# A quantised convolution run two images ahead, and the last two images interleaved

**Profiler page.** The page is one execution under the profiler, slowest core; times in us unless marked ns, Lnnn a source line. Parts: engine busy times, 40 slices in busy tenths (PEclk is TensorE's granted clock), DMA queues, the critical chain, the costliest instruction groups (busy, mean ns, idle before and its releaser), DMA issues.

```text
span 406.7 us, 11776 instructions
## 1 busy us (share of the span) xinstructions
PE 311.2 (77%) x5344; PEld 127.9 (31%) x5344; DVE 304.6 (75%) x446; ACT 230.4 (57%) x239; POOL 106.7 (26%) x184
## 2 busy tenths in 40 slices
PE   0000100658999999999999999999999999997970
PEld 0000100526343334334333433333343334333520
DVE  3829899694487789769887977897697889557144
ACT  1089995444162774485476618645853775285434
POOL 0289867106030303302130313033020400100000
PEclk9999999997999999999999999999999999998995
DMA  7999400000000031005001300400050022005005
GB/s 268 406 421 432 171 1 1 2 0 2 3 2 3 2 156 56 2 3 208 2 3 79 132 2 2 180 32 2 3 208 3 2 105 106 2 3 209 2 2 206
DMA packets 4178, 34.79 MB, mean 86 GB/s; under 512 B 608, under 2 KB 768, under 8 KB 1280
## 3 DMA queue, kind: packets, MB, share of 16 engines
q1 hardware_dynamic: 4128, 34.04, 20.5%
HBM read 17.26 MB, written 16.78 MB: 84 GB/s over the span
## 4 chain that ended last, share of the span: by engine, by line
PE 52%; DVE 36%; POOL 4%; issue 2%; DMA 2%; ACT 1%; SPq 0%; DVEq 0%; POOLq 0%
PE ring L818 36%; DVE bn_c L688 10%; PE ring L870 8%; DVE amax L620 7%; DVE xs L705 7%; DVE qpad L665 4%; PE ring L824 3%; DMA xs<-w_dram 2%; PE ring L777 2%; POOL apad L485 2%; PE gathered_in L770 2%; DVE own_stat_c L695 1%; DVE bn_x L678 1%; DVE xs L672 1%; DVE bn_x L598 1%
## 5 line engine op out<-in xcount | busy, mean ns | idle before, releaser
L688 DVE BATCH_NORM_STATS2 bn_c<-ring 128x6 f32<-128x512 f32 x128 | 82.6, 687 | 59.6 <-PE ring L824 59.6
L338 ACT COPY apad<-ring 128x1024 f32<-128x1024 f32 x32 | 32.2, 1006 | 62.6 <-DVE bn_c L688 62.6
L818 PE MATMUL ring<-hpad,own 64*32 64x512 f32 x512 | 67.1, 592 | 0.0
L824 PE MATMUL ring<-apad,own 64*32 64x512 f32 x512 | 67.1, 592 | 0.0
L818 PE MATMUL ring<-apad,own 64*32 64x512 f32 x512 | 66.9, 592 | 0.0
L824 PE MATMUL ring<-hpad,own 64*32 64x512 f32 x512 | 66.9, 592 | 0.0
L824 PE MATMUL ring<-apad,side 64*32 64x512 f32 x512 | 66.6, 587 | 0.0
L818 PE MATMUL ring<-hpad,vert 64*32 64x512 f32 x512 | 66.6, 587 | 0.0
L818 PE MATMUL ring<-apad,vert 64*32 64x512 f32 x512 | 66.4, 587 | 0.0
L824 PE MATMUL ring<-hpad,side 64*32 64x512 f32 x512 | 66.3, 587 | 0.0
L338 ACT COPY hpad<-ring 128x1024 f32<-128x1024 f32 x32 | 32.5, 1016 | 35.0 <-DVE bn_c L688 34.4
(11 more groups left out here) (109 smaller groups left out, 476.5 us busy)
## 6 DMA issues: line engine op xcount, KB each, us to landing
xs<-x_dram SPq DMA_DIRECT2D x8, 2048.0 KB, 9.8
out_dram<-xs SPq DMA_DIRECT2D x14, 1024.0 KB, 3.9
out_dram<-xs SPq DMA_DIRECT2D x4, 512.0 KB, 2.9
xs<-w_dram SPq DMA_DIRECT2D x1, 288.0 KB, 9.8
const<-const_dram SPq DMA_DIRECT2D x1, 146.0 KB, 2.4
xs<-w_dram SPq DMA_DIRECT2D x1, 36.0 KB, 1.6
bias<-bias_dram SPq DMA_DIRECT2D x1, 0.5 KB, 2.2
```

Of the source, the lines that this page charges most:

```text
L338: nc.scalar.copy(unit_of(tile, u), grid(slot(FIRST[v] + u))).then_inc(taken[v], 1)
L688: ins = nc.vector.bn_stats(bn[s][:, u * UBANKS + h, :], ring[:, (FIRST[v] + u) % SLOTS, h, :])
L818: nc.tensor.matmul(bank_out(u, v, hp, C * (2 * px + py), C), wv[q0:q0 + 64, v - 1, px, py, :], window(tile, u * UBANKS + hp, dy, 0, q0, 64 ...
L824: ins = nc.tensor.matmul(bank_out(u, v, hx, C * (2 * px + py), C), ws[q0:q0 + 64, v - 1, px, py, :], window(tile, u * UBANKS + hx, 0, dx, ...
```

**Timings so far.**

| What | Value |
| --- | --- |
| time, median of 3 runs | 409.96 us (408.22 to 411.0) |
| the profiled execution's own time | 408.46 us |
| its span in the profile | 406.7 us |
| PE busy | 311.2 us (77%) |
| DVE busy | 304.6 us (75%) |
| ACT busy | 230.4 us (57%) |
| POOL busy | 106.7 us (26%) |
| granted TensorE clock, mean | 0.976 |
| DVE conv statistics, L688, 128x512 | 687 ns each, 128 |
| DVE x1 residual, L672, 128x1024 | 1276 ns each, 32 |
| DVE x1 statistics, L678, 128x512 | 677 ns each, 64 |
| DVE rounding, L665, 128x1024 | 1086 ns each, 32 |
| DVE output residual, L705, 128x1024 | 1272 ns each, 32 |
| ACT normalisation into `apad`, L349 | 1235 ns each, 32 |

**Computes.**

```python
x = x + _L0_conv_ref(_gn(x), w0, b0)        # conv0
x = x + _L1_conv_ref(_gn(x), w1, w2)        # conv1, conv2
# _L0_conv_ref: input and weights quantised with one scale for the whole tensor,
#   q = clip(round(t * 127 / max|t|)); 3x3 conv of the q, times sx*sw/127^2, plus bias
# _L1_conv_ref: h = lrelu(instnorm(conv3x3(image, w1)))
#               return lrelu(instnorm(conv3x3(h, w2)))
# instnorm: mean and variance over the pixels of one channel of one image; lrelu slope 0.2
```

**Patch.** Conv0 of images 0 and 1 run back to back, and period t then runs conv1 of t, conv0 of t+2 and conv2 of t. Image 1 is quantised by GpSimd alone, in three passes, into a tile of its own (`q_one`, in the space of `apad[1]`, with the intermediate in `hpad`). The last two images run as conv1 of 6, conv1 of 7, conv2 of 6, conv2 of 7, where the h of image 7 lies in `h_last`, in the space of images 0 and 1 in `xs`, stored by then. The two `keep_clock` calls outside the first phase are gone; scale and shift have two columns, one for even and one for odd images.

```diff
+        q_one = apad[1][:]...bitcast(F16)[:, 0:PAD * PAD]...
+        h_last = xs[:, 0:PAD * PAD].rearrange("p (r c) -> p r c", c=PAD)
...
-        FIRST = {1: 0, 0: UNITS, 2: 2 * UNITS}
+        ORDER = [(0, 0), (0, 1)]
+        for t in range(B - 2):
+            ORDER += [(1, t), (0, t + 2), (2, t)]
+        ORDER += [(1, B - 2), (1, B - 1), (2, B - 2), (2, B - 1)]
+        def place(v, b, u):
+            return UNITS * ORDER.index((v, b)) + u
...
 # ScalarE
+            def last_periods():
+                t, z = B - 2, B - 1
+                take(2, t - 1, 3, apad[(t - 1) % 2])
+                norm_out(t - 1, 0)
+                take(1, t, 0, hpad)
+                norm_out(t - 1, 1)
+                norm_out(t - 1, 2)
+                take(1, t, 1, hpad)
+                norm_out(t - 1, 3)
+                take(1, t, 2, hpad)
+                make_a(z, 0)
+                make_a(z, 1)
+                take(1, t, 3, hpad)
+                make_a(z, 2)
+                make_a(z, 3)
+                for n in range(4):
+                    make_h(t, n)
+                for u in range(UNITS):
+                    take(1, z, u, h_last)
+                take(2, t, 0, apad[t % 2])
+                for n in range(4):
+                    make_h(z, n)
+                take(2, t, 1, apad[t % 2])
+                take(2, t, 2, apad[t % 2])
+                take(2, t, 3, apad[t % 2])
+                norm_out(t, 0)
...
+            for n in range(4):
+                make_a(0, n)
+            for t in range(B - 2):
                 period(t)
+            last_periods()
...
 # GpSimd
+            def quantise_one(n):
+                r0, r1 = EDGES[n:n + 2]
+                rows = flat(hpad)[:, r0 * BLK:r1 * BLK]
+                nc.gpsimd.tensor_scalar(rows, xs_rows(1, r0, r1), q_scale[:, 1:2], q_shift[:, 1:2], ALU.mult, ALU.add
+                                        ).then_inc(q_one_step, 1)
+                pool.wait_ge(q_one_step, 2 * n + 1)
+                nc.gpsimd.tensor_scalar(rows, rows, 1.0, ROUND, ALU.mult, ALU.add).then_inc(q_one_step, 1)
+                pool.wait_ge(q_one_step, 2 * n + 2)
+                nc.gpsimd.tensor_scalar(rows_of(q_one, r0, r1), grid(rows), 1.0, -ROUND, ALU.mult, ALU.add
+                                        ).then_inc(q_one_ready, 1)
             pool.wait_ge(max_done, B + 1)
+            zero_border(q_one)
+            pool.wait_ge(quant_known, 1)
+            for n in range(4):
+                quantise_one(n)
+            zero_border(apad[0]).then_inc(pads_zero, 1)
+            pool.wait_ge(q_one_ready, 4)
+            zero_border(hpad).then_inc(pads_zero, 1)
...
+            norm_x1(0)
+            quant_pieces(2, 0)
+            quant_pieces(2, 2)
+            pool.wait_ge(conv_done[0], UNITS * 2)
+            zero_border(apad[1]).then_inc(pads_zero, 1)
+            norm_x1(1)
...
 # VectorE
             for n in range(4):
                 rounded(0, n)
+            x1_unit(0, 0)
+            x1_unit(0, 1)
+            x1_stats(0, 0)
+            x1_unit(0, 2)
+            x1_unit(0, 3)
+            x1_stats(0, 1)
+            x1_stats(0, 2)
+            x1_stats(0, 3)
+            spread_stats("x1", 0)
+            group_moments("x1", 0)
+            for u in range(UNITS):
+                x1_unit(1, u)
+            for u in range(UNITS):
+                x1_stats(1, u)
+            spread_stats("x1", 1)
+            for n in range(4):
+                rounded(2, n)
+            for t in range(B - 2):
                 period(t)
+            last_periods()
...
 # TensorE
-            period(-1)
+            for u in range(UNITS):
+                conv0_pair(0, u)
+            conv0_pair(1, 0)
+            conv0_pair(1, 1)
+            conv0_pair(1, 2)
+            gather("x1", 0)
+            conv0_pair(1, 3)
             pe.wait_ge(weights12_ready, 1)
-            for t in range(B + 1):
-                period(t)
+            for t in range(B - 2):
+                conv(1, t, gather_early=("c2", t - 1) if t >= 1 else None, gather_late=("x1", 1) if t == 0 else None)
+                conv0_pair(t + 2, 0)
+                conv0_pair(t + 2, 1, gather_after=("c1", t))
+                conv0_pair(t + 2, 2)
+                conv0_pair(t + 2, 3)
+                conv(2, t, gather_late=("x1", t + 2))
+            conv(1, B - 2, gather_early=("c2", B - 3))
+            conv(1, B - 1, gather_early=("c1", B - 2))
+            conv(2, B - 2, gather_early=("c1", B - 1))
+            conv(2, B - 1, gather_early=("c2", B - 2))
+            gather("c2", B - 1)
```

More of the change, by code:

```diff
@@ L206, in conv_block_kernel @@
         out_ready = sem("out_ready")
+        q_one_step = sem("q_one_step")
+        q_one_ready = sem("q_one_ready")
+        h_last_zero = sem("h_last_zero")
+        stored_first = sem("stored_first")
         stored = sem("stored")
@@ L226, in flat, with param @@
             return tile[:].rearrange("p r c -> p (r c)")[:, 0:COLS]
-        def slot(n):
-            return ring[:, n % SLOTS, :, :].rearrange("p b c -> p (b c)")
+        def param(ap, b):
+            return ap[:, b % 2:b % 2 + 1]
         gn_tiles = [apad[0], apad[1], hpad]
@@ L238, in conv_block_kernel, with ring_of, slot, h_tile @@
         gn_cut = COLS // 2
-        FIRST = {1: 0, 0: UNITS, 2: 2 * UNITS}
+        ORDER = [(0, 0), (0, 1)]
[4 more added lines that the diff above has]
+            return UNITS * ORDER.index((v, b)) + u
+        def ring_of(v, b, u):
+            return ring[:, place(v, b, u) % SLOTS, :, :]
+        def slot(v, b, u):
+            return ring_of(v, b, u).rearrange("p b c -> p (b c)")
+        def h_tile(t):
+            return h_last if t == B - 1 else hpad
         block = ctx.enter_context(nc.Block())
@@ L337, in take @@
                 act.wait_ge(counted[v], UNITS * t + u + 1)
-                nc.scalar.copy(unit_of(tile, u), grid(slot(FIRST[v] + u))).then_inc(taken[v], 1)
+                if v == 1 and u == 0 and t == 0:
+                    act.wait_ge(pads_zero, 2)
+                if v == 1 and u == 0 and t == B - 1:
+                    act.wait_ge(h_last_zero, 1)
+                nc.scalar.copy(unit_of(tile, u), grid(slot(v, t, u))).then_inc(taken[v], 1)
             def make_a(b, n):
@@ L357, in make_h @@
                     act.wait_ge(taken[1], UNITS * (t + 1))
-                rows = rows_of(hpad, r0, r1)
-                nc.scalar.activation(rows, rows, ACT.Prelu, bias=shift["c1"][:], scale=scale["c1"][:],
+                rows = rows_of(h_tile(t), r0, r1)
+                nc.scalar.activation(rows, rows, ACT.Prelu, bias=param(shift["c1"], t), scale=param(scale["c1"], t),
                                      alpha=SLOPE).then_inc(h_ready, 1)
@@ L367, in norm_out @@
                 rows = unit_of(apad[t % 2], u)
-                nc.scalar.activation(rows, rows, ACT.Prelu, bias=shift["c2"][:], scale=scale["c2"][:],
+                nc.scalar.activation(rows, rows, ACT.Prelu, bias=param(shift["c2"], t), scale=param(scale["c2"], t),
                                      alpha=SLOPE).then_inc(out_norm, 1)
             def period(t):
-                before, now, after = t >= 1, 0 <= t < B, t + 1 < B
+                before = t >= 1
                 if before:
@@ L395, in period @@
[L395 to L399, removed]
+                take(1, t, 2, hpad)
[4 more added lines that the diff above has]
+                take(2, t, 1, apad[t % 2])
+                make_a(t + 1, 0)
+                make_a(t + 1, 1)
+                take(2, t, 2, apad[t % 2])
@@ new lines, in period @@
+                make_a(t + 1, 2)
+                make_a(t + 1, 3)
+            def last_periods():
+                t, z = B - 2, B - 1
+                take(2, t - 1, 3, apad[(t - 1) % 2])
+                norm_out(t - 1, 0)
+                take(1, t, 0, hpad)
+                norm_out(t - 1, 1)
+                norm_out(t - 1, 2)
+                take(1, t, 1, hpad)
+                norm_out(t - 1, 3)
+                take(1, t, 2, hpad)
+                make_a(z, 0)
+                make_a(z, 1)
+                take(1, t, 3, hpad)
+                make_a(z, 2)
+                make_a(z, 3)
+                for n in range(4):
+                    make_h(t, n)
+                for u in range(UNITS):
+                    take(1, z, u, h_last)
+                take(2, t, 0, apad[t % 2])
+                for n in range(4):
+                    make_h(z, n)
+                take(2, t, 1, apad[t % 2])
+                take(2, t, 2, apad[t % 2])
+                take(2, t, 3, apad[t % 2])
+                norm_out(t, 0)
+                take(2, z, 0, apad[z % 2])
+                norm_out(t, 1)
+                norm_out(t, 2)
+                take(2, z, 1, apad[z % 2])
+                norm_out(t, 3)
+                take(2, z, 2, apad[z % 2])
+                take(2, z, 3, apad[z % 2])
+                for u in range(UNITS):
+                    norm_out(z, u)
@@ L500, in _, with zero_border @@
```

(134 more changed lines are left out.)

69 lines of the change are left out of this document (31 added, 38 removed).

**Estimate beforehand.** TensorE was taken to bound the kernel once it runs, with a period of 37.0 us. The terms -9.0, +4.0 and -4.1 summed to -9.1 us, 400.9 us from 409.96; expected 401 us, range 396.5 to 405.8.

**Effect.** The kernel needs nearly the same time, 0.48% less.

| | before | after |
| --- | --- | --- |
| time, median of 20 runs each | 409.81 us | 407.65 us (406.41 to 408.79) |
| span of the profiled execution (its time) | 406.7 us (408.46) | 405.3 us (407.1) |
| first matmul of conv1 of image 0 | 98.73 | 101.02 |
| first matmul of conv2 of image 0 | 120.31 | 129.58 |
| end of the last image's last statistics | 394.58 | 393.17 |

The ratio is 0.9952 (95% interval 0.9939 to 0.9964): half a per cent faster, where 2.2% was forecast. The chain that ended last shows where the start went. Its columns are start us, us, what.

What follows compares the result with a forecast made beforehand.

Steps and rivals of the forecast that it cites:

- a period's conv0 falls away: Steady periods: conv0 of image 1 moves into the hole before conv1 of image 0, so one period's conv0 goes, minus 9.0 us.
- later start of the steady periods: Start: conv1 of image 0 starts near 98 or 99, as before, then stalls 3 to 4 us on VectorE, plus 4.0.
- the end: Last two images: interleaving removes 8.2 us, new waits of 2.6 and 0.6 and statistics 0.9 later; net minus 4.1 us.
- plus 4: Conv1 of image 0: stalls 3 to 4 us because VectorE is busy until 110 and unit 0's release is wanted at 108.
- The stop itself: Conv1 of image 0: TensorE stalls 3 to 4 us while VectorE works through other items before the first conv1 statistics.
- the 16 us forecast: VectorE before the first conv1 statistics: x1, its statistics and rounding of image 2 take about 16 us, from 94 until 110.
- a way to 410 us: Start: slowed GpSimd passes and TensorE's lower clock delay conv1 and first statistics another 9 us; within 1% 0.12, slower 0.05.
- That GpSimd has image 1 quantised by 92 or 93: Start: GpSimd's 4 x 3 passes of 1.23 us, with handshakes about 16 us, finish image 1 by 92 or 93.
- The stop before conv1 of image 7: End: conv1 of image 7 waits until image 5's output has left the tile its input overwrites, plus 2.6 us.
- the last statistics: End: image 6's outputs delay the last statistics by 0.9 us.
- The wait for a slot held by ScalarE: End: ScalarE's queue holds a slot, 0.6 us.
- the steady periods: Middle of the kernel: the periods keep their order; before the change a period was 37.0 us.

**Why the prediction was wrong.**

Forecast were 401 us, a gain of 9.1; measured 407.65, a gain of 2.2 (ratio 0.9952, interval 0.9939 to 0.9964). The direction was right. The delay at the start was mis-sized: one mechanism of it was missing (GpSimd's 6.6 us behind the reduction) and one was left at nothing in the sum (the low clock). The positions in the two profiled executions (spans 1.4 us apart) give the sum:

| term | forecast | measured |
| --- | --- | --- |
| a period's conv0 falls away | -9.0 | -7.8 |
| later start of the steady periods | +4.0 | +9.3 |
| the end | -4.1 | -2.9 |
| sum | -9.1 | -1.4 |

The 9.3 us are read directly. Of the other two only the sum, -10.7 us, is; it is split by counting the stops of the end.

**The main cause: the start gives back 9.3 us.** Conv2 of image 0 starts at 129.58 instead of 120.31. The step that failed is that conv1 of image 0 would start as before and stall 3 to 4 us, "plus 4". Measured, the delay has four parts: conv1 starts 2.3 us later (101.02 instead of 98.73) where nothing was forecast, TensorE stops for 4.59 us inside it, the clock behind the stop costs about 1.7 us, and 0.7 us are not traced further. Two causes were shown by taking them away. With VectorE's rounding of image 2 moved behind the first conv1 statistics, conv2 of image 0 starts 7.0 us earlier (stop and low clock are gone with it). Without the reduction over partitions ahead of GpSimd's passes it starts 3.1 us earlier, of which 0.8 is the reduction's own time and 2.3 GpSimd's late start.

- *The stop itself* was foreseen: VectorE has x1 of image 1, its statistics and the rounding of image 2 in its queue ahead of the first conv1 statistics, and meanwhile the ring (the PSUM slots that take TensorE's results) has no free slot. It is the largest part, and a matter of order. That queue took the 16 us forecast, but from 96.5, not 94. With the rounding of image 2 moved behind those first statistics and nothing else changed, the kernel took 402.42 us (ratio 0.9813, 0.9772 to 0.9853): 5.2 us better than the changed kernel, TensorE did not stop in conv1, and conv2 of image 0 started at 122.56.
- *The clock* was left out of the sum and named only as part of a way to 410 us. In the five microseconds behind the stop the granted clock is 0.66, a mix of the levels 2.4 and 1.2 GHz, and groups of matmuls stand 0.85 us apart instead of 0.43. With 60 matmuls that compute nothing in the stop, the clock stayed at 1.00, conv1 to conv2 took 26.82 us instead of 28.56, and the kernel 405.95 us, 1.7 less by either measure. The Trainium skill, "TensorE: Matmul & The Clock Gate", section "What's actually happening", says that activity releases a throttle which is otherwise on; this trace agrees: the granted clock is 0.50 from 117 to 119 us, behind the 4.59 idle microseconds, and 1.00 from 119 to 121, after TensorE had been at work again.
- *That GpSimd has image 1 quantised by 92 or 93* failed: it was 97.1. Its twelve passes were not slowed, as the way to 410 us had it, but took 13.8 us where about 16 were allowed. The first starts at 83.37, 6.6 us after the scale is known. That holds up TensorE at conv0 of image 1, and VectorE waits 2.43 us for a small matmul behind it. In the kernel before, GpSimd was idle for 17.71 us behind the same reduction over partitions, so the delay cost nothing there; the trace did hold a sign of it, 9.64 us with no wait shown between the first reduction of the program and the ordinary operation behind it. With the second reduction taken out (each partition's own maximum in its place, which changes the result) and the border memsets kept, the first pass started 0.1 us after the scale.
- *What the delay is worth* is read from the start of conv2 of image 0, in one execution of each kernel. Taking out the reduction moves it 3.1 us earlier in the changed kernel, 3.5 us with VectorE's rounding moved as well, and 0.8 us in the kernel before, where nothing waits for GpSimd. So about 2.3 to 2.7 of the 6.6 us were on the path, with either order. The medians of the same pairs (1.8, 3.9 and 1.1 us) point the same way but can't settle the size: the interval of the last alone is 0.8 to 2.3 us, and the profiled execution without the reduction lost 1.7 us to the clock near its end.

**The conv0 was over-priced by about 1.2 us.** 9.0 us was the period less two convolutions, and that remainder holds the waits around the convolutions too. From the first matmul of conv0 of image 2 to conv2 of image 0, the changed kernel's trace has 122.02 to 129.58, 7.6 us.

**The end was right but for one stop.** The stop before conv1 of image 7 was put at 2.6 us and took 2.54; the last statistics were to come 0.9 us later and came 0.8 later. (The prediction has conv1 of image 7 start at 356.6 in the kernel before; the trace has 356.71, which changes nothing.) The wait for a slot held by ScalarE was put at 0.6 us and took 1.83: conv1 of image 7 asks for that slot at 355.2, and ScalarE is at work on h of image 6 until 356.1 before it copies the unit out. The interleave was needed: with the last two images one after the other again, and the start and the periods of the change kept, the kernel took 415.68 us in one run, more than before the change, since the conv0 taken from beside image 6 had hidden a wait there. That run was put at 418.7, with two holes of 8.1 us; they took 8.2 and 6.6.

**Held:** the steady periods keep 37.0 us.

With both losses of the start taken away the kernel took 398.56 us, below the 401 forecast, and conv2 of image 0 started at 119.10; 0.8 us of that is the reduction itself, and this kernel does not compute the reference's result. The kernel with only the rounding moved, 402.42 us, does.

**What to carry to other kernels.**

When a hole on the bounding engine is filled with work from a later stage, list everything that work puts into the queues of the other engines, and place it behind the first operation that frees a buffer of the bounding engine: here 5.2 us hung on the place of four rounding instructions. An idle engine is not a ready one: before giving it work at a new time, look at what it did last, because time that it spends unseen in an idle stretch becomes a delay when work is put there; a row with "issue" behind it elsewhere in the same trace can show its size. And a stop of several microseconds on TensorE can cost more than itself, so price the slow matmuls behind it from the trace's own rows.

**What the runs showed of the hardware that was not expected.**

The same stop does not always cost the same clock. The stop of 2.54 us before conv1 of image 7 is there in both the changed kernel and the one without the second reduction (it ends at 342.76 in the latter). Windows around it (columns: length, busy us of PE, PEld, DVE, ACT, POOL, granted clock, DMA share, GB/s), first of the changed kernel:

```profile
343.00:348.00 5.00, 2.46 (x48) 0.94 (x48) 3.13 (x6) 4.53 (x5) 0.00 (x0) 1.00 0.72 295
348.00:353.00 5.00, 5.00 (x98) 1.89 (x90) 1.31 (x3) 3.54 (x4) 1.01 (x3) 1.00 0.02 3
```

and of the kernel with each partition's own maximum in place of the second reduction:

```profile
340.00:345.00 5.00, 2.46 (x40) 1.04 (x40) 2.97 (x6) 4.69 (x5) 0.00 (x0) 0.86 0.70 288
345.00:350.00 5.00, 5.00 (x74) 1.76 (x66) 0.21 (x1) 1.87 (x2) 1.01 (x3) 0.80 0.01 3
```

In the one the clock stays at 1.00, in the other it falls to 0.86 and 0.80, and the work up to the next stop takes 11.0 us (342.76 to 353.77) instead of 9.3 (345.92 to 355.23). The kernel with both losses of the start removed lost the same 1.7 us there; the one with the rounding moved and the one with the 60 matmuls in the first stop did not. That is one execution of each of five kernels, and the two that lost it are the two without the reduction, so the profiles alone don't rule out that the edit decides it. The 20 runs of the changed kernel point to chance: their mean granted clock was 0.983 or 0.984 in five of them, with a median of 406.8 us, and 0.976 to 0.981 in the other fifteen, with 408.1 us. The profiled one, without the loss, is of the first kind, and 1.7 us at half the clock is 0.004 of the mean, an estimate from the spans. Where the fifteen lost their time was not profiled. A single profile of such a kernel can be off by 1.7 us.
